# Causal attention in a decoder layer: where the mask of the row maxima is added, and the order within a third of a step

## The chip, the cores and the metric

One Trainium2 chip, and on it one core (core 0). The metric is the time on the device of one execution of the whole decoder layer, in microseconds (us). The kernel before took 3343.41 us (median of 3 runs, 3342.08 to 3344.5).

## What is computed

A post-norm decoder layer over 4 batches of 1024 rows of width 1024: a linear attention with a projection, then causal softmax attention (16 heads of 64) of the rows to a context of the same length, then a feed-forward mixture, each with a residual and a layer norm. The change lies in the softmax attention:

```
scores = jnp.einsum('bhqd,bhkd->bhqk', q, kj) * SCALE
causal = j0 + k_off > q_idx
scores = jnp.where(causal[None, None], -jnp.inf, scores)
chunk_max = scores.max(axis=-1, keepdims=True)
...
exp_c = jnp.exp(scores - new_m)
...
x = _layernorm(x + _L0_xattn_ref(x, ctx_2048, ctx_2048), axis=-1)
```

So each query row needs the maximum of its scores over the keys up to itself, the exponentials of the scores less that maximum, and the weighted sum of the values.

## The kernel before

The layer is a row of stages, each a block with one program per engine; `stage_attention` is the one that changes. It handles the 64 heads (4 batches x 16) one after the other; `heads` unrolls the first two and the last six, and loops over the rest in fours. The 1024 queries and 1024 keys of a head are 8 tiles of 128.

Scores are made twice. The first time (`maxima` on TensorE, L980) queries lie on partitions, so that VectorE can take the row maximum along the free axis; one product serves there where the second time takes two. It runs in 12 pieces, called slots 0 to 11, of 256 to 512 keys. 8 of the 12 touch the diagonal, and there a second product (L983), identity times `mask_q`, adds a large negative number above the diagonal. VectorE reduces each piece to one column (L1073), joins the pieces (`join_maxima`, L1080), TensorE transposes the 128 x 8 maxima (`transposed_maxima`, L991), VectorE turns them into a row to subtract (`shift_row`, L1088), and a DMA puts that row into `q_shift`. The second time (`scores`, two f32 products, L1001 and L1005, and for 8 of 12 pieces a mask product, L1007) keys lie on partitions and the shift is already in. ScalarE exponentiates (L930) and rounds to f16 (`w_hi`, L934), GpSimd makes the remainder (`w_lo`, L949), and TensorE multiplies both with the values (`values`, L1028 with w_hi and 195 columns, L1030 with w_lo and 130 columns), 36 pairs a head. `sum_parts` (VectorE, L1101) adds up column groups of the result, bank by bank, and `normalise` (L1110, L1113) divides.

The order is written out by hand. The period of a head has 4 steps (0 to 3), each of 3 thirds. A third of head h issues one piece of the scores of h, one piece of the maxima of the next head (steps 0 and 1: slots 6 to 11) or the one after that (steps 2 and 3: slots 0 to 5), and three pairs of value products of a step that lies 3 steps back. In the first third of step 2 the transposition stands behind the values.

Two buffers `ps_m` in PSUM hold the pieces of the maxima in turn; the transposed maxima count as slot 12 of their head. A product may start when VectorE has read the slot two before it:

```
M_SLOTS = len(m_pieces) + 1
...
pe.wait_ge(m_read, n * M_SLOTS + slot + 1)
if slot == 2 * EACH + 2 and not (h is first_head or h is second_head):
    pe.wait_ge(o_final, n - 1)
out, at = ps_m[(u * M_SLOTS + slot) % 2], i * P - first
```

`m_read` starts at 2. The wait for `o_final` at slot 8 is there since `normalise` borrows the buffer of slot 6 for its reciprocals.

## Time and profile before

| | us |
|---|---|
| median of the runs | 3343.41 |
| the profiled execution, its own time | 3339.53 |
| its span, first to last instruction | 3337.8 |
| PE busy in the span | 3165.9 (95%) |
| DVE busy | 1969.9 (59%) |
| POOL busy | 1373.8 (41%) |
| ACT busy | 1103.4 (33%) |
| DVE, reads of the maxima (L1073), 768 | 419.9 |
| the attention stage, first to last maxima product | 1613.0 to 2507.0 |
| mask products of the maxima (L983), 512 of them | 1614.0 to 2507.3 |

PE is TensorE's matmul, PEld its weight loads, DVE is VectorE, ACT ScalarE, POOL GpSimd. Shares of the span mix stages of different kinds; the attention stage is read by itself in the rows below. Durations of matmuls include their passage through the array and overlap the next one, so what a matmul costs is read from one start to the next. A weight load's row begins when the load begins.

### The profile page before, as it was taken

Reading aid. Unit: us, or ns where it says so; the run is one execution under the profiler, and the core shown is the slowest. Engines: PE = TensorE matmul, PEld = TensorE weight load, DVE = VectorE, ACT = ScalarE, POOL = GpSimd, SP = SyncE. Lnnn points to the kernel's source line nnn. Section 1 sums busy time; section 2 is a strip of 40 time slices with the busy share of each in tenths; the row PEclk is TensorE's granted clock in tenths of the full one; section 3 lists DMA queues with packets and bytes.
Section 4 is the critical chain, followed back from the end, with each engine's and each line's share of the span. In section 5 each row is a group of like instructions: output and inputs, shape, how many; then the busy total and the mean of one; then the engine's idle time right before and its main releaser. Section 6 shows DMA issues by size and latency. Waiting matters only on the chain. (4 is left out here: it accounts for less than half of the span.)

```text
span 3337.8 us, 56498 instructions
## 1 busy us (share of the span) xinstructions
PE 3165.9 (95%) x19456; PEld 2625.0 (79%) x19456; DVE 1969.9 (59%) x3292; ACT 1103.4 (33%) x1697; POOL 1373.8 (41%) x685
## 2 busy tenths in 40 slices
PE   6999999995999999999699999999997999999997
PEld 4888888874888888888477777777775888888886
DVE  4555555453333333333566666666664888888887
ACT  3322222223212212212377777777772000000000
POOL 2654555441223223222366666666663222222221
PEclk9999999996999999999799999999998999999998
DMA  6655545544333333332666666666677111111110
GB/s 213 217 214 214 213 180 208 202 168 157 121 126 113 107 126 113 107 126 89 150 162 161 161 158 159 157 157 158 158 185 288 57 69 63 69 63 69 63 69 38
DMA packets 261890, 469.52 MB, mean 141 GB/s; under 512 B 84048, under 2 KB 150224, under 8 KB 261584
## 3 DMA queue, kind: packets, MB, share of 16 engines
q1 hardware_dynamic: 185632, 400.17, 39.4%
q10 hardware_dynamic: 71600, 51.91, 4.7%
q0 software_dynamic: 4608, 16.78, 1.3%
q8 instruction: 30, 0.49, 0.1%
q14 instruction: 20, 0.16, 0.0%
HBM read 308.75 MB, written 159.78 MB: 140 GB/s over the span
## 5 line engine op out<-in xcount | busy, mean ns | idle before, releaser
L949 POOL TENSOR_TENSOR at_w_lo<-at_w_full,at_w_hi 128x1152 f16<-128x1152 f32 x256 | 609.9, 2382 | 321.6 <-ACT at_w_hi L934 319.7
L1073 DVE TENSOR_REDUCE at_mx<-at_ps_m 128x1 f32<-128x512 f32 (+3 forms) x768 | 419.9, 554 | 243.0 <-PE at_ps_m L983 138.7
L930 ACT ACTIVATE at_w_full<-at_ps_s 128x512 f32<-128x512 f32 (+3 forms) x768 | 372.1, 485 | 279.7 <-PE at_ps_s L1007 185.4
L1028 PE MATMUL at_ps_o<-at_v_parts,at_w_hi 128*128 128x195 bf16 x2304 | 409.5, 248 | 1.4 <-POOL at_w_lo L949 1.4
L1030 PE MATMUL at_ps_o<-at_v_parts,at_w_lo 128*128 128x130 bf16 x2304 | 387.3, 221 | 0.0
L980 PE MATMUL at_ps_m<-at_k_twice,at_q_split 128*128 128x512 f32 (+2 forms) x768 | 309.5, 405 | 24.8 <-DMA at_k_twice<-k_hi_d 21.6
L1001 PE MATMUL at_ps_s<-at_q_split,at_k_twice 128*128 128x512 f32 (+2 forms) x768 | 321.7, 419 | 0.4 <-ACT at_w_full L930 0.2
L71 PE MATMUL pr_ps_q<-pr_xt_hi,pr_w_hi 128*128 128x256 f32 x1024 | 294.1, 287 | 28.9 <-DVE pr_w_lo L718 28.8
L1420 DVE SCALAR_TENSOR_TENSOR ff_vx<-ff_h_x,ff_w 128x1024 bf16<-128x1024 f32 x256 | 315.2, 1231 | 4.5
L934 ACT ACTIVATE at_w_hi<-at_w_full 128x1152 f16<-128x1152 f32 x256 | 298.0, 1164 | 8.1
L72 PE MATMUL pr_ps_q<-pr_xt_lo,pr_w_hi 128*128 128x256 f32 x1024 | 291.5, 285 | 0.0
L73 PE MATMUL pr_ps_q<-pr_xt_hi,pr_w_lo 128*128 128x256 f32 x1024 | 291.4, 285 | 0.0
L1005 PE MATMUL at_ps_s<-at_q_shift,at_k_rest 128*128 128x512 f32 (+2 forms) x768 | 262.7, 342 | 1.7 <-DMA at_k_rest<-k_lo_d 1.7
L94 POOL TENSOR_TENSOR ff_mv<-ff_mv,ff_minus_half 128x1 f32<-128x1 f32 x64 | 94.2, 1472 | 395.3 <-DVE ff_mv L85 395.3
L1028 PEld LDWEIGHTS at_ps_o<-at_v_parts,at_w_hi 128*128 128x128 f16 x2304 | 225.7, 98 | 23.9 <-issue 8.8
L71 PE MATMUL pr_ps_o<-pr_w_hi,pr_y_hi 128*128 128x512 f32 x512 | 206.6, 404 | 32.3 <-DVE pr_y_lo L694 32.3
L1030 PEld LDWEIGHTS at_ps_o<-at_v_parts,at_w_lo 128*128 128x128 f16 x2304 | 225.2, 98 | 0.0
L71 PE MATMUL kv_ps_k<-kv_w_hi,kv_xt_hi 128*128 128x512 f32 x512 | 201.3, 393 | 23.6 <-DVE kv_w_lo L385 22.6
L71 PEld LDWEIGHTS pr_ps_q<-pr_xt_hi,pr_w_hi 128*128 128x128 f32 x1024 | 198.1, 193 | 31.0 <-issue 16.0
L71 PE MATMUL kv_ps_v<-kv_w_hi,kv_xt_hi 128*128 128x512 f32 x512 | 200.7, 392 | 8.8 <-DVE kv_w_lo L385 8.7
L71 PE MATMUL ff_ps_h<-ff_w_hi,ff_x2t_hi 128*128 128x512 f32 x512 | 204.0, 398 | 3.9 <-DVE ff_x2t_lo L1404 3.9
L73 PE MATMUL pr_ps_o<-pr_w_hi,pr_y_lo 128*128 128x512 f32 x512 | 205.2, 401 | 0.0
(153 smaller groups left out, 7325.1 us busy)
## 6 DMA issues: line engine op xcount, KB each, us to landing
at_k_twice<-k_hi_d SPq DMA_DIRECT2D x128, 256.0 KB, 5.4
v_parts_d<-kv_cv_parts SPq DMA_DIRECT2D x32, 780.0 KB, 6.8
at_v_parts<-v_parts_d SPq DMA_DIRECT2D x64, 390.0 KB, 3.2
kv_xt_raw<-in_x_t SPq DMA_DIRECT2D x32, 512.0 KB, 5.8
kv_w_raw<-in_ctx_t SPq DMA_DIRECT2D x32, 512.0 KB, 6.8
kv_w_raw<-in_ctx_v SPq DMA_DIRECT2D x32, 512.0 KB, 6.8
k_hi_d<-kv_ck_hi SPq DMA_DIRECT2D x32, 512.0 KB, 2.8
k_lo_d<-kv_ck_lo SPq DMA_DIRECT2D x32, 512.0 KB, 3.0
```

The costliest lines, as they stand in the source:

```text
L71: pe.matmul(out, lhs_hi, rhs_hi, start=first, stop=False)
L72: pe.matmul(out, lhs_hi, rhs_lo, start=False, stop=False)
L73: return pe.matmul(out, lhs_lo, rhs_hi, start=False, stop=last)
L930: act.activation(w_full[:, p, at + start:at + last], ps_s[slot % 2][:, start - first:last - first], ACT.Exp, scale=DH ** -0.5).then_inc(w_ ...
L934: act.activation(w_hi[:, p, :], w_full[:, p, :], ACT.Copy).then_inc(w_hi_ready, 1)
L949: pool.tensor_tensor(w_lo[:, p, :], w_full[:, p, :], w_hi[:, p, :], ALU.subtract).then_inc(w_lo_ready, 1)
L980: mm = pe.matmul(out[:, 0:last - first], q_split[:, a, i * P:(i + 1) * P], k_twice[:, a, first:last], start=True, stop=not diagonal)
L1001: pe.matmul(out, k_twice[:, a, keys], q_split[:, a, first:last], start=True, stop=False)
L1028: pe.matmul(o_tile(i, VCOLS), w_hi[:, p, at:at + P], v_parts[:, u, j, :], start=opens, stop=False, skip_group_check=True)
L1030: mm = pe.matmul(o_tile(i, VLESS), w_lo[:, p, at:at + P], v_parts[:, u, j, 0:VLESS], start=False, stop=j == min(i, TPB // 2), skip_group_c ...
L1073: dve.tensor_reduce(mx2[:, u, i, x:x + 1], ps_m[(u * M_SLOTS + slot) % 2][:, 0:min(last, (i + 1) * P) - first], AX_X, ALU.max).then_inc(m_ ...
L1420: dve.scalar_tensor_tensor(out=product, in0=h, scalar=0.0, in1=w2[:, k, :], op0=ALU.max, op1=ALU.mult, accum_out=logits[:, k:k + 1]).then_ ...
```

## The change

The mask of the maxima leaves TensorE. `mask_q` becomes 128 x 512 in f32, and for the 8 pieces at the diagonal VectorE adds it and takes the maximum in one instruction (`tensor_tensor_reduce`), which also writes the masked piece to a scratch tile; a wait for an older read and a step on a semaphore `gate` stand ahead of it. Within a third TensorE's order becomes maxima, scores, mask of the scores, values, where it was scores, mask of the scores, maxima, mask of the maxima, values. The transposition moves behind the first two score products of step 2, with a semaphore of its own. Of each pair of value products w_lo comes first. On VectorE `shift_row` comes right behind `join_maxima`, and three of the four `sum_parts` one place later. To make room in SBUF one buffer of the feed-forward stage moves from what is held through attention (`x2_rows`, 2 tiles to 1) to that stage's own memory (`h_x2`, 2 to 3).

```diff
--- before.py
+++ after.py
...
-        mask_q = c.sb("at_mask_q", [P, P], BF16)
+        mask_q = c.sb("at_mask_q", [P, BANK])
+        masked = c.sb("at_masked", [P, 2, BANK], BF16)
+        gate = c.sem("at_gate")
...
+        t_ready = c.sem("at_t_ready")
...
-                pool.affine_select(out=mask_q[:, :], in_=mask_q[:, :], pattern=[[-1, P]], compare_op=ALU.is_ge,
-                                   fill=MASKED, base=0, channel_multiplier=1).then_inc(consts, 1)
+                pool.affine_select(out=mask_q[:, :], in_=mask_q[:, :], pattern=[[-1, BANK]], compare_op=ALU.is_ge,
+                                   fill=MASKED, base=BANK - P, channel_multiplier=1).then_inc(consts, 1)
...
@@ -975,12 +978,9 @@
-                    out, at = ps_m[(u * M_SLOTS + slot) % 2], i * P - first
-                    diagonal = 0 <= at < last - first
+                    out = ps_m[(u * M_SLOTS + slot) % 2]
                     mm = pe.matmul(out[:, 0:last - first], q_split[:, a, i * P:(i + 1) * P],
-                                   k_twice[:, a, first:last], start=True, stop=not diagonal)
-                    if diagonal:
-                        mm = pe.matmul(out[:, at:at + P], ident16[:, :], mask_q[:, :], start=False, stop=True)
+                                   k_twice[:, a, first:last], start=True, stop=True)
                     mm.then_inc(m_ready, 1)
...
@@ -989,7 +989,7 @@
-                                 ).then_inc(m_ready, 1)
+                                 ).then_inc(t_ready, 1)
@@ -1003,10 +1003,14 @@
                     mm = pe.matmul(out, k_rest[:, u, keys], q_shift[:, u, first:last], start=False, stop=part > 0)
+                    if part > 0:
+                        mm.then_inc(s_ready, 1)
+
+                def mask_scores(h, p, x):
+                    j, part, first, last, _ = s_pieces[p][x]
                     if part == 0:
-                        mm = pe.matmul(ps_s[slot % 2][:, j * P - first:(j + 1) * P - first], ident16[:, :],
-                                       mask_k[:, :], start=False, stop=True)
-                    mm.then_inc(s_ready, 1)
+                        pe.matmul(ps_s[(p * EACH + x) % 2][:, j * P - first:(j + 1) * P - first], ident16[:, :],
+                                  mask_k[:, :], start=False, stop=True).then_inc(s_ready, 1)
...
@@ -1025,9 +1029,9 @@
-                        pe.matmul(o_tile(i, VCOLS), w_hi[:, p, at:at + P], v_parts[:, u, j, :],
+                        pe.matmul(o_tile(i, VLESS), w_lo[:, p, at:at + P], v_parts[:, u, j, 0:VLESS],
                                   start=opens, stop=False, skip_group_check=True)
-                        mm = pe.matmul(o_tile(i, VLESS), w_lo[:, p, at:at + P], v_parts[:, u, j, 0:VLESS],
+                        mm = pe.matmul(o_tile(i, VCOLS), w_hi[:, p, at:at + P], v_parts[:, u, j, :],
                                        start=False, stop=j == min(i, TPB // 2), skip_group_check=True)
...
@@ -1039,15 +1043,13 @@
                         for x in range(EACH):
-                            scores(h, p, x)
-                            if p == 2 and x == 0:
-                                if late:
-                                    values(*late, x)
-                                if after:
-                                    transposed_maxima(after)
                             if soon:
                                 maxima(soon, (p + 2) % STEPS * EACH + x)
-                            if late and not (p == 2 and x == 0):
+                            scores(h, p, x)
+                            if p == 2 and x == 0 and after:
+                                transposed_maxima(after)
+                            mask_scores(h, p, x)
+                            if late:
                                 values(*late, x)
...
@@ -1069,10 +1071,16 @@
-                    dve.wait_ge(m_ready, n * M_SLOTS + slot + 1)
-                    dve.tensor_reduce(mx2[:, u, i, x:x + 1],
-                                      ps_m[(u * M_SLOTS + slot) % 2][:, 0:min(last, (i + 1) * P) - first],
-                                      AX_X, ALU.max).then_inc(m_read, 1)
+                    dve.wait_ge(m_ready, n * len(m_pieces) + slot + 1)
+                    width = min(last, (i + 1) * P) - first
+                    found = ps_m[(u * M_SLOTS + slot) % 2][:, 0:width]
+                    if last > i * P:
+                        dve.wait_ge(m_read, n * M_SLOTS + slot + 1)
+                        dve.sem_inc(gate, 1)
+                        dve.tensor_tensor_reduce(masked[:, (u * M_SLOTS + slot) % 2, 0:width], found, mask_q[:, BANK - width:BANK], 1.0, -3.0e38,
+                                                 ALU.add, ALU.max, mx2[:, u, i, x:x + 1]).then_inc(m_read, 1)
+                    else:
+                        dve.tensor_reduce(mx2[:, u, i, x:x + 1], found, AX_X, ALU.max).then_inc(m_read, 1)
...
@@ -1082,7 +1090,7 @@
-                    dve.wait_ge(m_ready, n * M_SLOTS + M_SLOTS)
+                    dve.wait_ge(t_ready, n + 1)
...
@@ -1126,15 +1134,14 @@
                     if after:
                         join_maxima(after)
-                    if before:
-                        sum_parts(before, 1)
-                    if after:
                         shift_row(after)
                     for x in range(EACH):
                         if after2:
                             maxima(after2, x)
-                        if x < 2 and before:
-                            sum_parts(before, 2 + x)
+                        if x > 0 and before:
+                            sum_parts(before, x)
+                    if before:
+                        sum_parts(before, 3)
...
@@ -1484,7 +1491,7 @@
-        self.x2_rows = c.sb("ff_x2", [P, 2, D])
+        self.x2_rows = c.sb("ff_x2", [P, D])
```

What the program's order shows at three places, in one of the four copies of the period in the loop. TensorE, first third of step 2, before: the six value products, the transposition and then slot 0.

```order
L1028 MATMUL at_ps_o<-at_v_parts,at_w_hi 128x195 [waits at_w_lo_ready]
L1030 MATMUL at_ps_o<-at_v_parts,at_w_lo 128x130
L1028 MATMUL at_ps_o<-at_v_parts,at_w_hi 128x195
L1030 MATMUL at_ps_o<-at_v_parts,at_w_lo 128x130
L1028 MATMUL at_ps_o<-at_v_parts,at_w_hi 128x195
L1030 MATMUL at_ps_o<-at_v_parts,at_w_lo 128x130
L989 REGISTER_ALU
L990 REGISTER_ALU [waits at_m_done]
L991 MATMUL at_ps_m<-ident,at_mx 8x128 [waits at_m_read]
L973 ISA
L975 ISA [waits at_k_loaded0,at_q_loaded0]
L980 MATMUL at_ps_m<-at_k_twice,at_q_split 128x512 [waits at_m_read]
```

And now:

```order
L976 ISA
L978 ISA [waits at_k_loaded0,at_q_loaded0]
L982 MATMUL at_ps_m<-at_k_twice,at_q_split 128x512 [waits at_m_read]
L999 REGISTER_ALU
L1001 MATMUL at_ps_s<-at_q_split,at_k_twice 128x256 [waits at_w_full_ready]
L1005 MATMUL at_ps_s<-at_q_shift,at_k_rest 128x256
L990 REGISTER_ALU [waits at_m_done]
L991 MATMUL at_ps_m<-ident,at_mx 8x128 [waits at_m_read]
L1012 MATMUL at_ps_s<-at_mask_k,at_ident 128x128
L1025 REGISTER_ALU
L1032 MATMUL at_ps_o<-at_v_parts,at_w_lo 128x130 [waits at_w_lo_ready]
L1034 MATMUL at_ps_o<-at_v_parts,at_w_hi 128x195
```

Slot 0 (L982) now opens the third, and the transposition stands between the scores and their mask, ahead of the values.

TensorE, last third of step 3, before: scores, their mask, slot 5 and its mask, then the values.

```order
L999 REGISTER_ALU
L1001 MATMUL at_ps_s<-at_q_split,at_k_twice 128x512 [waits at_w_full_ready]
L1005 MATMUL at_ps_s<-at_q_shift,at_k_rest 128x512
L1007 MATMUL at_ps_s<-at_mask_k,at_ident 128x128
L975 REGISTER_ALU
L980 MATMUL at_ps_m<-at_k_twice,at_q_split 128x256 [waits at_m_read]
L983 MATMUL at_ps_m<-at_mask_q,at_ident 128x128
L1026 REGISTER_ALU
L1028 MATMUL at_ps_o<-at_v_parts,at_w_hi 128x195 [waits at_o_copied]
L1030 MATMUL at_ps_o<-at_v_parts,at_w_lo 128x130
```

And now:

```order
L978 REGISTER_ALU
L982 MATMUL at_ps_m<-at_k_twice,at_q_split 128x256 [waits at_m_read]
L999 REGISTER_ALU
L1001 MATMUL at_ps_s<-at_q_split,at_k_twice 128x512 [waits at_w_full_ready]
L1005 MATMUL at_ps_s<-at_q_shift,at_k_rest 128x512
L1012 MATMUL at_ps_s<-at_mask_k,at_ident 128x128
L1030 REGISTER_ALU
L1032 MATMUL at_ps_o<-at_v_parts,at_w_lo 128x130 [waits at_o_copied]
L1034 MATMUL at_ps_o<-at_v_parts,at_w_hi 128x195
```

The three f32 products stand together, one mask product is left, and w_lo (L1032) comes before w_hi (L1034).

VectorE, end of step 1 to the start of step 2, before: the reads of slots 10 and 11, the join, a sum of parts, the shift row.

```order
L1072 REGISTER_ALU
L1073 TENSOR_REDUCE at_mx<-at_ps_m 128x1 [waits at_m_ready]
L1072 REGISTER_ALU
L1073 TENSOR_REDUCE at_mx<-at_ps_m 128x1 [waits at_m_ready]
L1079 REGISTER_ALU
L1080 TENSOR_REDUCE at_mx<-at_mx 128x8 [waits at_m_read]
L1097 REGISTER_ALU
L1101 TENSOR_REDUCE at_o_raw<-at_ps_o 128x130 [waits at_o_ready]
L1085 REGISTER_ALU
L1087 ISA [waits at_m_ready]
L1088 TENSOR_SCALAR at_minus_max<-at_ps_m 8x128 [waits at_shift_loaded1]
```

And now, from slot 11 on (the masked read is shown as ISA with two rows, the second the accumulator's):

```order
L1074 REGISTER_ALU
L1078 REGISTER_ALU [waits at_m_ready]
L1080 ISA at_masked,at_mx<-at_ps_m,at_mask_q 128x384 [waits at_m_read]
L1080 ISA at_mx 128x1
L1087 REGISTER_ALU
L1088 TENSOR_REDUCE at_mx<-at_mx 128x8 [waits at_m_read]
L1093 REGISTER_ALU
L1095 ISA [waits at_t_ready]
L1096 TENSOR_SCALAR at_minus_max<-at_ps_m 8x128 [waits at_shift_loaded1]
L1074 ISA [waits at_m_done]
L1083 TENSOR_REDUCE at_mx<-at_ps_m 128x1 [waits at_m_ready]
```

The sum of parts (L1101) has gone from between the join and the shift row, and the masked read has two register steps ahead of it.

## Rows read from the trace of the kernel before

**Rows 1.** Stretches: us; busy us of PE, PEld, DVE, ACT, POOL; clock; DMA; GB/s.
```profile
1700.00:1800.00 100.00, 99.75 (x887) 79.36 (x886) 68.08 (x142) 72.05 (x114) 67.08 (x29) 1.00 0.66 160
...
2300.00:2400.00 100.00, 99.75 (x886) 79.30 (x884) 68.39 (x143) 71.99 (x114) 66.72 (x29) 1.00 0.63 157
```

**Rows 2.** Waits, 1700 to 2400 us: who, for whom, total us, times, longest.
```profile
DVE at_mx L1073 <- PE at_ps_m L983: 107.2, 198, 0.8
```

**Rows 3.** Time line, PE, a third of step 3: start us, duration us, instruction.
```profile
2006.28 0.23 PE L1007 MATMUL at_ps_s<-at_mask_k,at_ident 128*128 128x128 bf16 x1
2006.32 0.36 PE L980 MATMUL at_ps_m<-at_k_twice,at_q_split 128*128 128x256 f32 x1
2006.52 0.23 PE L983 MATMUL at_ps_m<-at_mask_q,at_ident 128*128 128x128 bf16 x1
2006.59 0.25 PE L1028 MATMUL at_ps_o<-at_v_parts,at_w_hi 128*128 128x195 bf16 x1
2006.67 0.22 PE L1030 MATMUL at_ps_o<-at_v_parts,at_w_lo 128*128 128x130 bf16 x1
2006.73 0.25 PE L1028 MATMUL at_ps_o<-at_v_parts,at_w_hi 128*128 128x195 bf16 x1
```

**Rows 4.** The same view, a third whose scores have no mask.
```profile
2008.86 0.28 PE L980 MATMUL at_ps_m<-at_k_twice,at_q_split 128*128 128x256 f32 x1
2008.98 0.23 PE L983 MATMUL at_ps_m<-at_mask_q,at_ident 128*128 128x128 bf16 x1
```

**Rows 5.** Time line of the weight loads (PEld) where that third ends.
```profile
2006.96 0.19 PEld L1001 LDWEIGHTS at_ps_s<-at_q_split,at_k_twice 128*128 128x128 f32 x1
2007.07 0.19 PEld L1005 LDWEIGHTS at_ps_s<-at_q_shift,at_k_rest 128*128 128x128 f32 x1
```

**Rows 6.** Time line of PE: slot 6 in one head and four later.
```profile
2007.58 0.48 PE L980 MATMUL at_ps_m<-at_k_twice,at_q_split 128*128 128x512 f32 x1
...
2064.05 0.48 PE L980 MATMUL at_ps_m<-at_k_twice,at_q_split 128*128 128x512 f32 x1
```

**Rows 7.** Time lines of DVE, PE and PEld, slots 6 to 8.
```profile
2008.10 0.69 DVE L1073 TENSOR_REDUCE at_mx<-at_ps_m 128x1 f32<-128x512 f32 x1 [1.02 <-PE at_ps_m L980]
...
2009.07 0.69 DVE L1113 TENSOR_TENSOR at_o_sum<-at_o_raw,at_ps_m 128x512 f32<-128x512 f32 x1
...
2009.77 0.23 PE L1007 MATMUL at_ps_s<-at_mask_k,at_ident 128*128 128x128 bf16 x1
...
2009.87 0.19 PEld L980 LDWEIGHTS at_ps_m<-at_k_twice,at_q_split 128*128 128x128 f32 x1
```

**Rows 8.** Time line of PE: starts of step 1's last third and the next.
```profile
2012.96 0.36 PE L1001 MATMUL at_ps_s<-at_q_split,at_k_twice 128*128 128x256 f32 x1
...
2014.05 0.36 PE L1001 MATMUL at_ps_s<-at_q_split,at_k_twice 128*128 128x256 f32 x1
```

**Rows 9.** Time line of DVE: normalisation in the next head.
```profile
2022.84 0.21 DVE L1110 RECIPROCAL at_ps_m<-at_o_raw 128x8 f32<-128x8 f32 x1
2023.18 0.69 DVE L1113 TENSOR_TENSOR at_o_sum<-at_o_raw,at_ps_m 128x512 f32<-128x512 f32 x1
```

**Rows 10.** Time lines of DVE, PEld and PE at the first two transpositions.
```profile
1623.09 0.28 DVE L1088 TENSOR_SCALAR at_minus_max<-at_ps_m 8x128 fp32r<-8x128 f32 x1 [0.47 <-PE at_ps_m L991]
...
1623.42 0.29 PEld L980 LDWEIGHTS at_ps_m<-at_k_twice,at_q_split 128*128 128x128 f32 x1 [0.39 <-DVE at_minus_max L1088]
...
1634.52 0.27 PE L991 MATMUL at_ps_m<-ident,at_mx 128*8 128x128 f32 x1 [0.50 <-DVE at_mx L1080]
...
1634.83 0.28 DVE L1088 TENSOR_SCALAR at_minus_max<-at_ps_m 8x128 fp32r<-8x128 f32 x1 [0.37 <-PE at_ps_m L991]
```

**Rows 11.** Time line of DVE in the feed-forward stage: an instruction with accumulator.
```profile
2904.56 1.22 DVE L1420 SCALAR_TENSOR_TENSOR ff_vx<-ff_h_x,ff_w 128x1024 bf16<-128x1024 f32 x1
2905.71 0.08 DVE L1420 DVE_READ_ACCUMULATOR ff_vx<-ff_h_x,ff_w 128x1 f32 x1
2905.83 1.22 DVE L1420 SCALAR_TENSOR_TENSOR ff_vx<-ff_h_x,ff_w 128x1024 bf16<-128x1024 f32 x1
```

More of the change, by code:

```diff
@@ L884, in first_rows_ahead @@
                     sp.dma_start(ahead.x1_rows[:, :], x1[0:P, :]).then_inc(ahead.x1_loaded, 16)
-                    sp.dma_start(ahead.x2_rows[:, 0, :].rearrange("p (h d) -> p h d", h=H),
+                    sp.dma_start(ahead.x2_rows[:, :].rearrange("p (h d) -> p h d", h=H),
                                  attn.rearrange("(t p) (h d) -> t p h d", p=P, d=DH)[0]
@@ L1174, in stage_ffn @@
         u_hi, u_lo = c.sb("ff_u_hi", [P, RC, D], F32R), c.sb("ff_u_lo", [P, RC, D], F32R)
-        h_x2 = c.sb("ff_h_x2", [P, 2, D])
+        h_x2 = c.sb("ff_h_x2", [P, 3, D])
         w2 = c.sb("ff_w2", [P, K, D])
@@ L1181, in stage_ffn @@
         h = h_x2[:, 0, :]
-        x2 = [x2_rows[:, 0, :], x2_rows[:, 1, :], h_x2[:, 1, :]]
+        x2 = [x2_rows[:, :], h_x2[:, 1, :], h_x2[:, 2, :]]
         vx = c.sb("ff_vx", [P, KR])
```

## Prediction

> **What bounds the kernel now.** I read the busy time by stretches first. In the attention stage TensorE is busy 99.75 of 100 us at the full granted clock, VectorE 68 [rows 1]; ScalarE (72) and GpSimd (67) have as much room. Then the list of waits for 1700 to 2400 us: VectorE waits for TensorE (107.2 us in 198 waits on the mask product alone [rows 2]), and no wait of TensorE for another engine is listed. So TensorE's own instruction stream sets the time of a head, and what VectorE does is hidden until TensorE must wait for it. A head takes 14.12 us: the product of slot 6 starts at 2007.58 and, four heads on, at 2064.05 [rows 6], so 56.47 / 4. Some 62 of the 64 heads run the full pattern (the last two compute no maxima for a later head).
>
> A busy TensorE is not TensorE at its peak, so I priced everything from start to start in the time line, not by durations. In one third of a step [rows 3] a value product with w_hi takes 0.08 us (2006.59 to 2006.67) and one with w_lo 0.06 (2006.67 to 2006.73). When an f32 product follows, its weights begin to load only as the last w_lo product begins, at 2006.96, and the next weights follow at 2007.07 [rows 5]: 0.11 us instead of 0.06. A short product cannot cover an f32 weight load, and this decides what the reordering is worth.
>
> **What TensorE saves, per head.**
> (a) The 8 products that add the maxima's mask go: 0.07 us from 2006.52 to 2006.59 [rows 3]; the rounded rows alternate between 0.06 and 0.07, so 0.065 x 8 = 0.52.
> (b) The 8 products that add the scores' mask stay, but a bf16 product follows them instead of the f32 product of the maxima. Mask and a 256-column maxima product now take 0.24 us together (2006.28 to 2006.52 [rows 3]); the same maxima product behind an f32 product takes 0.12 (2008.86 to 2008.98 [rows 4]). The mask costs 0.12 where it stands, and like (a) 0.065 where it will stand: 0.055 x 8 = 0.44.
> (c) In the value products w_lo now comes first, so the longer w_hi stands in front of the f32 load. The last pair costs 0.08 + 0.11 today and 0.06 + 0.11 then, 0.02 to 0.03 less: 0.025 in each of 12 thirds, 0.30.
> Together 1.26; fewer changes between f32 and bf16 can add about 0.1 (within rounding), so I take 1.3, with 1.26 and 1.42 as ends.
>
> The Trainium skill, "TensorE: Matmul & The Clock Gate", section "Step-by-step: what each phase is for", says that the next tile's weights load while this tile's product runs. Taken as a full cover, that rule would make (b) and (c) worth nothing and leave (a) alone. The rows speak against full cover: the load starts with the product in front, but is 0.05 us longer than a w_lo product [rows 5]. The rule is a rival below.
>
> **What VectorE pays.** The 8 masked reads of a head become a sum with the mask and a maximum in one instruction, with an accumulator read behind it. For the first part the nearest row is a two-input instruction over 512 elements at 0.69 us, as long as the plain reduction over 512 [rows 7]; that is also the low end. For the accumulator: an instruction of this kind starts at 2904.56, its accumulator read at 2905.71, the next at 2905.83 [rows 11], so 1.27 instead of 1.22 us when someone waits, and 0.12 of VectorE's time. The high end is a sum and a reduction one after the other, 0.69 + 0.69 for 512. I take the low end, because the accumulating row over 1024 elements takes 1.22 us and so shows one pass. VectorE now works 0.683 x 14.12 = 9.6 us a head [rows 1]; 8 x 0.12 makes it 10.6, still far below TensorE.
>
> **Two waits that TensorE gets.** Both lie in step 2 and come from having two PSUM buffers for the maxima.
> (d) Slot 0 of the head after next now opens the first third of step 2, one third behind slot 11, and reuses its buffer; before, the scores, the values and the transposition lay between. The third from slot 11 on takes 2014.05 - 2012.96 = 1.09 today [rows 8] and, less its two masks' share and (c) (0.065 + 0.055 + 0.025), 0.94. Slot 0's weight load would be due 0.03 before that, 0.91 after slot 11's start. The chain against it: product to VectorE 0.52 for 512 columns (2007.58 [rows 6] to 2008.10 [rows 7]), 0.05 less for 384; the masked read has a semaphore step in front of it, for which I take the 0.13 from a reciprocal's end (2022.84 + 0.21) to 2023.18 [rows 9], an instruction with such a step ahead of it, less a plain release of 0.05 (1623.09 + 0.28 to 1623.42 [rows 10]), 0.08; the read 0.55 and its accumulator 0.05; release 0.05. Sum 1.20, so TensorE stands 0.3.
> (e) Slot 1 reuses the buffer of the transposed maxima. From the transposition to VectorE's shift row 0.31 (1634.52 to 1634.83 [rows 10]), the shift row 0.28, release 0.05: 0.64. TensorE's own work from there to slot 1's weight load is the transposition (0.08), the mask (0.07) and five value products (0.34): 0.49. It stands 0.15.
> (f) Slot 8 waits for the normalisation, as now: the mask product starts at 2009.77, the weight load behind it only at 2009.87, 0.11 after the end of VectorE's 2009.07 + 0.69 [rows 7]. Chain and TensorE's work shrink alike, so I set zero.
> (g) VectorE does the second sum of parts later, behind slot 1; its bank opens a step later, so nothing waits. The longer masks in SBUF and the moved rows of the feed-forward stage change no instruction there: zero, covered by nothing and needing nothing. In the 18 maxima ahead of the first head, removed products and longer reads cancel within 2 us.
> For (d) and (e) the ends are zero, if TensorE's queue hides the releases, and twice 0.45, if the semaphore steps cost more on each link.
>
> **Sum.** 1.3 - 0.45 = 0.85 us a head, x 62 = 53 us, and the first heads' rounding. The profiled execution took 3339.5 us (span 3337.8), which would become 3286.5; the median of the runs is 3343.4, 3.9 above it, so on that scale I predict **3290 us**.
>
> **Rivals.**
> 1. No new wait: slots 0 and 1 find their buffers read. For it: in the trace VectorE idles ahead of most reads of maxima [rows 2]. Against: the chain in (d) is made of measured links. It gives 1.42 x 62 = 88: 3255 us. Chance 0.18.
> 2. Waits twice as long, 0.9: 1.26 - 0.9 = 0.36, x 62 = 22: 3321 us. For it: each masked read has more semaphore steps than any read today. Against: VectorE has 13.3 - 10.6 = 2.7 us a head to spare at the new pace. Chance 0.20.
> 3. Every weight load is covered by whatever product stands in front: only (a) counts, 0.52 - 0.45 = 0.07, x 62 = 4: 3339 us. This is what the section named under (c) would lead to. Against it stand [rows 3, 5]. Chance 0.05.
> 4. Slower: the masked read makes two passes and VectorE becomes the bound. Place: the 8 masked reads; price: about 0.5 us each at a mean width of 352, 10.6 + 4 = 14.6 us a head, +0.5 x 62 = 31: 3374 us. It decides from 0.44 extra each ((14.12 - 10.6) / 8). Against: [rows 11]. Chance 0.05.
> That the mask stays on TensorE is excluded: the product is gone from its order.
>
> **How the numbers follow.** The forecast, with waits of 0.2 to 0.7 and savings of 1.26 to 1.42 (35 to 75 us off, 3268 to 3308), has 0.52. The range 3252 to 3325 holds it and rivals 1 and 2, leaving out 3 and 4 (0.10) and their likes. About 0.2% (6.7 us) is what a measurement can tell from no change: faster 0.88 (forecast, 1, most of 2), same 0.06 (mostly 3), slower 0.06 (4).
>
> **What would show it.** Right: no maxima mask row on TensorE; heads 13.1 to 13.4 us apart; TensorE waiting for VectorE at slot 0 of step 2 by about 0.3 us and at slot 1 by about 0.15; masked reads of 512 near 0.69 us with a row of 0.08 behind each. (b) and (c) are wrong if mask and last value product keep their spacing. The prediction is wrong if VectorE is busy over 95% of the stretch (rival 4), if no such waits appear (rival 1), or if the gain lies outside attention.

## The result and the profile after

The changed kernel took 3298.74 us (median of 4 runs, 3292.8 to 3304.02), the kernel before 3343.32 us beside it: ratio 0.9862, 95% interval 0.9841 to 0.9884, so 44.6 us less. The forecast was 3290 in a range of 3252 to 3325. The profiled execution took 3298.08 us (span 3296.4).

The stretches of the profile after, with the columns of [rows 1]:

```profile
1700.00:1800.00 100.00, 98.78 (x881) 78.67 (x878) 71.68 (x210) 74.94 (x121) 71.98 (x31) 1.00 0.67 167
2300.00:2400.00 100.00, 98.80 (x882) 78.97 (x880) 72.04 (x210) 75.22 (x122) 71.62 (x30) 1.00 0.66 166
```

TensorE is busy 1.0 us less in 100 than before; VectorE, ScalarE and GpSimd work more in each 100 us, since more heads pass in them. The waits of 1700 to 2400 us in the profile after (who, for whom: total us, times, longest):

```profile
PEld at_ps_m L982 <- DVE at_mx L1080: 19.1, 52, 0.4
...
PE at_ps_m L982 <- DVE at_mx L1080: 8.4, 52, 0.2
PEld at_ps_m L982 <- DVE at_minus_max L1096: 7.5, 39, 0.2
```

These are waits of TensorE for VectorE, of which before had none, in some 52 heads: 52 of one kind and 39, three heads of four, of the other. The time line of TensorE in the profile after (start us, duration us, instruction):

```profile
2000.38 0.42 PE L982 MATMUL at_ps_m<-at_k_twice,at_q_split 128*128 128x384 f32 x1
...
2001.29 0.25 PE L1034 MATMUL at_ps_o<-at_v_parts,at_w_hi 128*128 128x195 bf16 x1
2001.70 0.50 PE L982 MATMUL at_ps_m<-at_k_twice,at_q_split 128*128 128x512 f32 x1 [0.16 <-DVE at_mx L1080]
...
2002.27 0.27 PE L991 MATMUL at_ps_m<-ident,at_mx 128*8 128x128 f32 x1
...
2002.77 0.24 PE L1034 MATMUL at_ps_o<-at_v_parts,at_w_hi 128*128 128x195 bf16 x1
2002.91 0.50 PE L982 MATMUL at_ps_m<-at_k_twice,at_q_split 128*128 128x512 f32 x1
...
2007.04 0.25 PE L1034 MATMUL at_ps_o<-at_v_parts,at_w_hi 128*128 128x195 bf16 x1
2007.07 0.36 PE L982 MATMUL at_ps_m<-at_k_twice,at_q_split 128*128 128x256 f32 x1
2007.27 0.39 PE L1001 MATMUL at_ps_s<-at_q_split,at_k_twice 128*128 128x512 f32 x1
2007.50 0.40 PE L1005 MATMUL at_ps_s<-at_q_shift,at_k_rest 128*128 128x512 f32 x1
2007.74 0.23 PE L1012 MATMUL at_ps_s<-at_mask_k,at_ident 128*128 128x128 bf16 x1
2007.80 0.22 PE L1032 MATMUL at_ps_o<-at_v_parts,at_w_lo 128*128 128x130 bf16 x1
...
2008.17 0.48 PE L982 MATMUL at_ps_m<-at_k_twice,at_q_split 128*128 128x512 f32 x1
...
2021.47 0.48 PE L982 MATMUL at_ps_m<-at_k_twice,at_q_split 128*128 128x512 f32 x1
```

Read it from start to start. A free maxima product begins 0.03 us after the last w_hi (2007.04 to 2007.07). At slot 0 that distance is 0.41 (2001.29 to 2001.70), so TensorE stands 0.38; at slot 1 it is 0.14 here, 0.21 in the mean of the heads. The head shown is the short one of four: the row of maxima (L1096) begins 0.30 or 0.31 us after the transposition in one head of four, 0.40 or 0.41 in the other three, and slot 1 starts 0.05 or 0.06 behind the row's end in all of them. A third with a mask takes 1.10 us (2007.07 to 2008.17), and slot 6 comes back after 13.30 us (2008.17 to 2021.47; over four heads 13.35, against 14.12 in [rows 6]). VectorE ahead of the same slot 0:

```profile
1999.96 0.69 DVE L1080 CUSTOM_DVE_ANT_0 at_masked<-at_ps_m,at_mask_q 128x512 bf16<-128x512 f32 x1 [0.92 <-PE at_ps_m L982]
2000.58 0.08 DVE L1080 DVE_READ_ACCUMULATOR2_ANT at_mx<- 128x1 f32 x1
2001.07 0.56 DVE L1080 CUSTOM_DVE_ANT_0 at_masked<-at_ps_m,at_mask_q 128x384 bf16<-128x384 f32 x1 [0.41 <-PE at_ps_m L982]
2001.56 0.09 DVE L1080 DVE_READ_ACCUMULATOR2_ANT at_mx<- 128x1 f32 x1
2001.68 0.17 DVE L1088 TENSOR_REDUCE at_mx<-at_mx 128x8 f32<-128x16 f32 x1
2002.57 0.28 DVE L1096 TENSOR_SCALAR at_minus_max<-at_ps_m 8x128 fp32r<-8x128 f32 x1 [0.73 <-PE at_ps_m L991]
```

The masked read of 512 lasts 0.69 us, as the plain one does in [rows 7]. Its accumulator row of 0.08 starts before the read's row is over and ends 0.01 behind it. The chain to slot 0 runs from slot 11's start at 2000.38: read at 2001.07, accumulator at 2001.56, over at 2001.65, slot 0 at 2001.70.

**Where the time went.** From the start of the first maxima product to that of the last value product the attention stage took 918.8 us before (1613.0 to 2531.8) and 882.3 after (1607.2 to 2489.5), 36.5 less, though 62 x 0.77 is 48. The rest is lost in the last heads. Transpositions that lay 13.2 to 13.5 us apart lie 16.89 apart once, and from the last one to the last value product pass 30.7 us, 23.2 before; together 11. The feed-forward stage is about as long as before (806.1 and 806.9). The last head's scores in TensorE's time line, and the stretch around them:

```profile
2470.79 0.77 PE L1005 MATMUL at_ps_s<-at_q_shift,at_k_rest 128*128 128x512 f32 x1 [6.17 <-DMA at_q_shift<-at_minus_max]
```

```profile
2460.00:2480.00 20.00, 13.68 (x107) 10.60 (x107) 3.16 (x6) 9.95 (x16) 9.35 (x4) 0.74 1.03 348
```

Two things fall together: the loads of the last heads land late while the DMA engines move 348 GB/s, and the granted clock is 0.74 in the mean of the stretch. The clock fell during the wait: it was still 1.00 from 2464 to 2466 us, when TensorE went idle, was 0.50 (1.2 GHz, the lower of its two levels) from 2468 on, and stayed there until some time after 2476, though TensorE worked again from 2470.79. The f32 product shown lasts 0.77 us in it, 0.40 at the full clock (2007.50 above). So some 6 us of work behind the wait went at half the clock, by estimate another 3 us lost.

The stage ahead of attention ended 5.8 us sooner than before, where no instruction was changed. The spans differ by 41.4 us (36.5 and 5.8, less the 0.8 of the feed-forward stage, rounded), and these 5.8 are not known to be the change's doing. In the ten experiments below attention began between 1609.8 and 1619.4 us with the same instructions ahead of it; totals therefore carry several us that the edits didn't make, and the distance between heads is the better measure.

### The profile page after: what moved, and what is told of

Its sections match the earlier page's. It is cut to its first block and busy times, and to the rows that moved or that the text cites. A ratio compares the mean times of both kernels' runs of the same rounds, so it can differ in the third digit from the quotient of the medians.

```text
span 3296.4 us, 56890 instructions
## 1 busy us (share of the span) xinstructions
PE 3109.4 (94%) x18944; PEld 2580.5 (78%) x18944; DVE 1972.2 (60%) x3804; ACT 1095.4 (33%) x1697; POOL 1373.9 (42%) x685
## 5 line engine op out<-in xcount | busy, mean ns | idle before, releaser
L933 ACT ACTIVATE at_w_full<-at_ps_s 128x512 f32<-128x512 f32 (+3 forms) x768 | 364.8, 486 | 251.3 <-PE at_ps_s L1012 170.8
L1034 PE MATMUL at_ps_o<-at_v_parts,at_w_hi 128*128 128x195 bf16 x2304 | 410.0, 248 | 0.0
L1032 PE MATMUL at_ps_o<-at_v_parts,at_w_lo 128*128 128x130 bf16 x2304 | 391.8, 223 | 1.4 <-POOL at_w_lo L952 1.4
L982 PE MATMUL at_ps_m<-at_k_twice,at_q_split 128*128 128x512 f32 (+2 forms) x768 | 332.6, 435 | 36.0 <-DMA at_k_twice<-k_hi_d 21.9
L1080 DVE CUSTOM_DVE_ANT_0 at_masked<-at_ps_m,at_mask_q 128x384 bf16<-128x384 f32 (+3 forms) x512 | 267.5, 523 | 129.8 <-PE at_ps_m L982 92.5
L1001 PE MATMUL at_ps_s<-at_q_split,at_k_twice 128*128 128x512 f32 (+2 forms) x768 | 265.9, 346 | 0.3 <-ACT at_w_full L933 0.3
L1032 PEld LDWEIGHTS at_ps_o<-at_v_parts,at_w_lo 128*128 128x128 f16 x2304 | 220.7, 98 | 57.2 <-issue 52.2
L1034 PEld LDWEIGHTS at_ps_o<-at_v_parts,at_w_hi 128*128 128x128 f16 x2304 | 226.6, 98 | 0.1
L72 PE MATMUL ff_ps_h<-ff_w_lo,ff_x2t_hi 128*128 128x512 f32 x512 | 203.6, 398 | 0.0
```

The lines of the kernel that those rows point to most:

```text
L72: pe.matmul(out, lhs_hi, rhs_lo, start=False, stop=False)
L933: act.activation(w_full[:, p, at + start:at + last], ps_s[slot % 2][:, start - first:last - first], ACT.Exp, scale=DH ** -0.5).then_inc(w_ ...
L982: mm = pe.matmul(out[:, 0:last - first], q_split[:, a, i * P:(i + 1) * P], k_twice[:, a, first:last], start=True, stop=True)
L1001: pe.matmul(out, k_twice[:, a, keys], q_split[:, a, first:last], start=True, stop=False)
L1032: pe.matmul(o_tile(i, VLESS), w_lo[:, p, at:at + P], v_parts[:, u, j, 0:VLESS], start=opens, stop=False, skip_group_check=True)
L1034: mm = pe.matmul(o_tile(i, VCOLS), w_hi[:, p, at:at + P], v_parts[:, u, j, :], start=False, stop=j == min(i, TPB // 2), skip_group_check=True)
```

## The experiments

Each is timed in five rounds beside the kernel before (3343.9 us in the first four, 3342.7 in the next four, 3341.3 in the last two). "Heads apart" is the mean of four successive distances between transpositions. The waits are means over the heads between 1700 and 2300 us: the start of a product less the start of the one ahead of it, less the same distance where the pair is free (0.03 behind w_hi, 0.04 behind the scores' mask; for the transposition, and slot 0 behind it, the distance in before or that of the same scores product elsewhere).

| kernel | heads apart | transposition | slot 0 | slot 1 | slot 2 | slot 8 |
|---|---|---|---|---|---|---|
| before | 14.12 | 0 | 0 | 0 | 0 | 0.17 |
| changed | 13.35 | 0 | 0.38 | 0.18 | 0 | 0.12 |
| mask alone | 13.96 | 0.10 | 0.13 | 0 | 0 | 0.23 |
| bank by slot | 13.06 | 0.11 | 0 | 0.18 | 0 | 0.13 |
| one third later | 13.09 | 0 | 0 | 0 | 0.33 | 0.12 |
| and reciprocals in SBUF | 12.99 | 0 | 0 | 0 | 0.33 | 0 |
| transposition ahead of the scores | 12.65 | 0 | 0 | 0 | 0 | 0 |

**1. High weights first again.** Part (c) undone.

```
-  pe.matmul(o_tile(i, VLESS), w_lo[...], v_parts[...], start=opens, stop=False, ...)
-  mm = pe.matmul(o_tile(i, VCOLS), w_hi[...], v_parts[...], start=False, ...)
+  pe.matmul(o_tile(i, VCOLS), w_hi[...], v_parts[...], start=opens, stop=False, ...)
+  mm = pe.matmul(o_tile(i, VLESS), w_lo[...], v_parts[...], start=False, ...)
```

> The changed kernel with the high weights' product first again in every pair of the values (part (c) undone alone). Theory: a third's last product covers the weight load of the f32 product behind it only if it is long; undone, each of 12 thirds a head lasts 0.02 to 0.03 us longer, so 0.30 us a head and 19 us in all: about 3317 us, heads 13.65 apart instead of 13.35. Rival (every weight load is covered by whatever product runs): no difference, 3298 us, heads 13.35 apart.

Measured: 3313.79 us (ratio 0.9906, 0.9887 to 0.9925), heads 13.58 apart. So (c) is worth 0.23 us a head, and the theory holds, with one thing that it left out. From the first value product of a third to the next maxima product the time line shows 0.026 to 0.028 us more in nine of the 12 thirds, as priced; in the two ahead of slots 0 and 1 nothing, and in the one ahead of slot 8 0.024 less. Those three end with TensorE waiting, and time saved ahead of a wait only makes the wait longer.

**2. The maxima's mask alone.** The changed kernel with before's order on TensorE and VectorE and high weights first.

```
   for x in range(EACH):
-      if soon: maxima(soon, ...)
       scores(h, p, x); mask_scores(h, p, x)
+      if p == 2 and x == 0: values(...); transposed_maxima(after)
+      if soon: maxima(soon, ...)
```

> The kernel before with only the maxima's mask moved to VectorE; scores, their mask, maxima, and high before low weights stay in the order of before. Theory (a): eight mask products of 0.065 us a head go, 0.52 us x 62 = 32 us: about 3311 us, heads 13.6 apart, and no wait at the first maxima of a head, whose place behind the transposed maxima is that of before. Rival 1 (the weight load behind the maxima is uncovered now, since the f32 product of the maxima itself stands ahead of the values): less, 3320 to 3335. Rival 2 (the order is what the time was gained by): near 3340.

Measured: 3337.73 us (0.9982, 0.9969 to 0.9996), heads 13.96 apart. The theory's 32 us were 6. Eight products of 0.065 did go; here is what came back, in TensorE's and then in VectorE's time line of this run:

```profile
2007.14 0.40 PE L982 MATMUL at_ps_m<-at_k_twice,at_q_split 128*128 128x512 f32 x1
2007.38 0.26 PE L1032 MATMUL at_ps_o<-at_v_parts,at_w_hi 128*128 128x195 bf16 x1
2007.48 0.22 PE L1034 MATMUL at_ps_o<-at_v_parts,at_w_lo 128*128 128x130 bf16 x1
...
2009.59 0.22 PE L1034 MATMUL at_ps_o<-at_v_parts,at_w_lo 128*128 128x130 bf16 x1
2009.75 0.27 PE L991 MATMUL at_ps_m<-ident,at_mx 128*8 128x128 f32 x1
2009.97 0.49 PE L982 MATMUL at_ps_m<-at_k_twice,at_q_split 128*128 128x512 f32 x1
```

```profile
2008.85 0.56 DVE L1083 CUSTOM_DVE_ANT_0 at_masked<-at_ps_m,at_mask_q 128x384 bf16<-128x384 f32 x1 [0.32 <-PE at_ps_m L982]
2009.33 0.08 DVE L1083 DVE_READ_ACCUMULATOR2_ANT at_mx<- 128x1 f32 x1
2009.45 0.17 DVE L1091 TENSOR_REDUCE at_mx<-at_mx 128x8 f32<-128x16 f32 x1
```

The masked read of slot 11 takes no longer than the plain one did (0.56 us), but it begins 0.70 us after the start of its product (2008.15 to 2008.85), where the plain one came 0.53 after it, with the mask product between. So the join begins late, at 2009.45, and the transposition, which needs its result, starts at 2009.75: 0.16 behind the last value product where before it was 0.06. Slot 0 follows 0.25 behind it in the mean, where it was 0.13; why is not shown. Together that is 0.23 us a head. The first w_hi product behind the f32 product takes 0.095 in the mean (2007.38 to 2007.48 here), not 0.083 as behind a mask product: 8 x 0.012 = 0.09. Slot 8 waits 0.06 more. 0.52 - 0.23 - 0.09 - 0.06 = 0.14; the heads show 0.16. In this order the late read meets TensorE at the transposition, a place where no wait had been named.

**3. Bank by slot.** Slot 0 no longer follows slot 11 into its bank; the transposed maxima do.

```
-  out = ps_m[(u * M_SLOTS + slot) % 2]
+  out = ps_m[slot % 2]
...
-  pe.wait_ge(m_read, n * M_SLOTS + slot + 1)
+  if slot > 0: pe.wait_ge(m_read, n * M_SLOTS + slot + 1)
+  elif h is not first_head: pe.wait_ge(m_read, n * M_SLOTS)
...
-  pe.transpose(ps_m[(u * M_SLOTS + slot) % 2][0:TPB, 0:P], ...)
+  pe.transpose(ps_m[1][0:TPB, 0:P], ...)
```

> The changed kernel with the bank of the maxima's products set by the slot of the head alone, so that the first product of a head goes to the bank that the last but one product of the head ahead left, and the transposed maxima to the bank of the last one, where they wait for the join of its read anyway. Nothing is computed otherwise. Theory: the 0.38 us that TensorE stands still ahead of each head's first maxima goes and nothing takes its place: 62 x 0.38 = 24 us less than the changed kernel, about 3275 us, heads 12.97 apart. Rival: VectorE is what is late there, and the wait moves to the second product of the head (behind the row of maxima), which grows from 0.15 to 0.5 us: 3290 to 3300 us, heads 13.3 apart.

Measured: 3281.86 us (0.9816, 0.9796 to 0.9836), heads 13.06 apart, 17 us less than the changed kernel. Theory and rival each had a part. TensorE, then VectorE:

```profile
2002.57 0.28 PE L1008 MATMUL at_ps_s<-at_q_shift,at_k_rest 128*128 128x256 f32 x1
2002.80 0.27 PE L994 MATMUL at_ps_m<-ident,at_mx 128*8 128x128 f32 x1
...
2003.31 0.24 PE L1037 MATMUL at_ps_o<-at_v_parts,at_w_hi 128*128 128x195 bf16 x1
2003.44 0.50 PE L985 MATMUL at_ps_m<-at_k_twice,at_q_split 128*128 128x512 f32 x1
```

```profile
2002.38 0.08 DVE L1083 DVE_READ_ACCUMULATOR2_ANT at_mx<- 128x1 f32 x1
2002.50 0.17 DVE L1091 TENSOR_REDUCE at_mx<-at_mx 128x8 f32<-128x16 f32 x1
```

The 0.38 at slot 0 went, but the transposition now comes 0.23 behind a product that takes 0.12 where nothing waits (2002.57 to 2002.80), because the join runs until 2002.67. So 0.11 came back, at the transposition and not at slot 1 as the rival said.

**4. Next head's loads first.**

```
+  if after: load_rest(after)
   if after3: load_wide(after3)
-  if after: load_rest(after)
```

> The changed kernel with the two loads of the next head's shifted queries and rest of the keys issued ahead of the four wide loads on SP's queue. Theory: in the last six heads, where the weights of the feed-forward stage are loaded too, the changed kernel's shorter heads leave these two loads late by 2 to 6 us a head; issued first they land in time, and 4 to 8 us of the last three heads come back: about 3292 us, with the wait of the scores' weights for them under 2 us in all. Rival: the transfers as a whole are what is late there (the rate is full), and the wait moves to the row of maxima or to the values: 3297 to 3300 us. Ahead of the last six heads nothing changes in either.

Measured: 3300.24 us (0.9866, 0.9845 to 0.9886), no gain. In the last heads of its profile no product waits for the rest of the keys any more (one weight load does, for 2.1 us; 8.7 in two waits in the profile after), but products wait 4.0 us in two waits for the row of maxima to land: the rival. Its attention stage is 8.1 us shorter than that of the profile after (874.2 and 882.3). But the profiles of experiments 1 and 3, with the loads in their old order, show about as much waiting (4.2 and 3.8 us), so with one profile each it is not shown that the new order earned this.

**5. The transposition one third later,** in the bank that slot 0 has left, on top of the third.

```
-  if p == 2 and x == 0 and after: transposed_maxima(after)
+  if p == 2 and x == 1 and after: transposed_maxima(after, after2)
```

> The kernel with the bank by slot, and the transposition of the maxima one third later (behind the scores of the second third of the step, in the bank that the first maxima of the next head have left; VectorE takes the row behind its read of those). Theory: VectorE's read and join of a head's last maxima are what TensorE was early for, at the first maxima (0.38 us), then, once that was free, at the transposition (0.11 us), and behind it at the second maxima (0.18 us); one third, about 1.1 us, is more than all of it, so the last two go as well: 0.29 us a head less than the kernel with the bank by slot, heads 12.77 apart, 18 us less: about 3264 us; if the row's read is late for the third maxima by up to 0.1 us, 12.87 apart and 3270. Rival (VectorE is busy enough by itself to hold the head up, so any place gives a wait): 13.0 apart or more, 3278 us or more.

Measured: 3282.32 us (0.9831, 0.9812 to 0.9851), heads 13.09 apart: the rival's number, by another mechanism. No wait is left at the transposition or at slots 0 and 1, and one came at slot 2 (TensorE's time line):

```profile
2004.38 0.27 PE L994 MATMUL at_ps_m<-ident,at_mx 128*8 128x128 f32 x1
...
2004.83 0.25 PE L1037 MATMUL at_ps_o<-at_v_parts,at_w_hi 128*128 128x195 bf16 x1
2005.12 0.36 PE L985 MATMUL at_ps_m<-at_k_twice,at_q_split 128*128 128x256 f32 x1
```

and VectorE's:

```profile
2004.69 0.28 DVE L1099 TENSOR_SCALAR at_minus_max<-at_ps_m 8x128 fp32r<-8x128 f32 x1 [0.86 <-PE at_ps_m L994]
```

VectorE was idle for 0.86 us when the transposition released it, so it isn't VectorE's load that holds the head up. From the transposition's start to the next product in its bank 0.74 us pass, of which TensorE has work for 0.48 (0.45 to the last w_hi, and 0.03). In the other three heads of four, whose row begins 0.41 after the transposition and not 0.31, 0.83 pass. The profile puts the rest down to no releaser. That it is the row which slot 2 waits for is shown by two things: the product starts 0.14 or 0.15 behind the row's end in every head, early row or late, and in experiment 9 only the transposition moves and the wait goes.

**6. Reciprocals in SBUF,** on top of the fifth: `inverse` is a buffer of its own, and slot 8's wait for `o_final` goes.

> As the run before it in this call, and the reciprocals of a head's sums stand in a small buffer of their own in SBUF instead of the bank that the ninth maxima of a head go to, so those wait no longer for the normalised output of an earlier head. Theory: the 0.12 to 0.15 us ahead of the ninth maxima of each head go: 8 us less than the run before it, heads 12.65 apart, about 3256 us. Rival (the reads behind the normalising on VectorE are late themselves): under 2 us, and a wait of the same length at the tenth maxima.

Measured: 3281.59 us (0.9819, 0.9803 to 0.9835). The wait at slot 8 is gone and heads are 12.99 apart, 0.10 less; the totals can't tell that from the run before.

**7. Early loads spread,** on the changed kernel.

```
-  AHEAD_ORDER = ((0,), (1,), (2,), (3, 4, 5), (6, 7, 8), (9, 10, 11))
+  AHEAD_ORDER = ((0, 1), (2, 3), (4,), (5,), (6,), (7, 8), (9, 10), (11,))
...
-  if isinstance(n, int) and n >= HEADS - 6: ...
+  if isinstance(n, int) and (n < 2 or n >= HEADS - 6): ...
```

> The changed kernel with the early loads of the feed-forward weights spread otherwise: two pieces in each of the first two heads, and 1, 1, 1, 2, 2, 1 in the last six where there were 1, 1, 1, 3, 3, 3. Theory: the loads of the shifted queries and of the rest of the keys stand behind those pieces in the last three heads, and the shorter heads no longer hide them; with fewer pieces the waits there (4 to 11 us in the profiles so far) fall under 1 us, each of the last heads is as long as the ones before: 3 to 8 us less, 3291 to 3296 us. Rival: what is late there is something else (the row of maxima's own landing), and the waits stay over 4 us; or the first heads lose as much as the last ones give.

Measured: 3303.33 us (0.9883, 0.9868 to 0.9898; 3293.3 to 3306.2), no gain in time. In its profile (span 3291.5) the last heads are 13.22, 13.29 and 12.76 apart, 21.8 us follow the last transposition, and TensorE waits for no load there: the place is what the theory said, and these heads take 12.5 us less than in the profile after. But the second half of the rival holds in part: two of the first heads lie 19.20 us apart, 13.40 in the changed kernel, since the row of maxima now lands late there:

```profile
1653.79 0.79 PE L1005 MATMUL at_ps_s<-at_q_shift,at_k_rest 128*128 128x512 f32 x1 [3.21 <-DMA at_q_shift<-at_minus_max]
```

The wait of 3.2 us costs 5.8, as the granted clock falls to 0.50 behind it until about 1659 us. The attention stage is 7.0 us shorter in this profile than in the profile after (875.3 and 882.3); the totals, in which the start of attention moves by more than that, don't show it.

**8. All parts together** (5, 6 and 7).

> All of it together: bank by slot, transposition one third later, reciprocals in SBUF, early loads spread. Theory: the parts add, since each is a wait of TensorE alone: 3256 less 3 to 8 us, 3248 to 3253 us, heads 12.65 apart with TensorE at work over 99% of a steady stretch. Rival: with shorter heads another engine or the transfers become the bound in the steady heads, and ScalarE or VectorE over 80% busy shows as waits of TensorE for the weights: 3260 us or more.

Measured: 3280.21 us (0.9811, 0.9795 to 0.9827), the rival's number, but not its mechanism: VectorE is 73% busy between 1700 and 2300 us, ScalarE 77%, and the 0.33 at slot 2 stayed. The spread loads cost again: two of the first heads lie 19.13 apart, and in the last ones products wait 3.3 us for loads.

**9. The transposition ahead of the scores,** on top of the eighth.

```
+  if p == 2 and x == 1 and after: transposed_maxima(after, after2)
   scores(h, p, x)
-  if p == 2 and x == 1 and after: transposed_maxima(after, after2)
```

> The kernel with all of the last call's parts, and the transposition ahead of the second third's scores instead of behind them. In the last call the 0.29 us of waits at the transposition and the second maxima went, and 0.33 us came at the third maxima, whose bank the row had not left yet: from the transposition's start to that product about 1.0 us passed. Theory: transposition, VectorE's row and the two signals between take about 1.0 us as one chain whatever stands around it, and two f32 products more in between (0.5 us) hide it: no wait at the third maxima, 0.2 to 0.3 us a head less (a part of it paid by the weight load of the scores behind the short transposition, up to 0.1), heads 12.7 to 12.8 apart where they are 12.99: 12 to 18 us less than the kernel of all parts, about 3265 us. Rival (the transposition waits now for the first maxima's read, which has 0.5 us less): the wait is at the transposition again, heads 12.95 or more apart, 3276 us or more.

Measured: 3266.73 us (0.9777, 0.9761 to 0.9793), the fastest kernel of the study. Its first stretch and TensorE's time line:

```profile
1700.00:1800.00 100.00, 100.00 (x926) 81.67 (x924) 75.42 (x223) 78.56 (x127) 78.00 (x32) 1.00 0.72 179
```

```profile
1999.54 0.27 PE L993 MATMUL at_ps_m<-ident,at_mx 128*8 128x128 f32 x1
1999.57 0.48 PE L1003 MATMUL at_ps_s<-at_q_split,at_k_twice 128*128 128x512 f32 x1
...
2000.47 0.25 PE L1036 MATMUL at_ps_o<-at_v_parts,at_w_hi 128*128 128x195 bf16 x1
2000.50 0.36 PE L984 MATMUL at_ps_m<-at_k_twice,at_q_split 128*128 128x256 f32 x1
```

Slot 2 stands 0.03 behind the last w_hi; TensorE is busy 600.00 of the 600 us from 1700 to 2300, and heads are 12.65 apart. Two of the first heads are still 15.93 apart. The changed kernel's 13.35 less its three waits (0.38 + 0.18 + 0.12) is 12.67. The theory's chain of 1.0 us was too long, though: in experiment 5 it is 0.74 to 0.84, and here 0.96 us of work lie in its way (1999.54 to 2000.50).

**10. The scores' mask behind the maxima,** in the kernel before: part (b) alone.

```
   scores(h, p, x)
-  (mask product inside scores)
   if soon: maxima(soon, ...)
+  if not (p == 2 and x == 0): mask_scores(h, p, x)
```

> The kernel before, with the scores' mask product moved behind the maxima's f32 product in every third but the one of the transposition; all mask products stay, on TensorE, and VectorE does what it did. This is part (b) alone, without a new wait: in seven thirds a head the f32 product of the maxima stands behind a long f32 product, and its weight load is covered; what then stands behind it, a bf16 product, has a short load. Theory: 0.055 (the prediction's price) to 0.09 us in each of the seven, 0.39 to 0.63 us a head, 24 to 39 us in all: 3304 to 3319 us, heads 13.5 to 13.75 apart where they were 14.12, no wait of TensorE. Rival (weight loads are covered whatever stands ahead, and the two mask products cost the same in any place): 3343 us, 14.1 apart.

Measured: 3313.95 us (0.9915, 0.99 to 0.993), heads 13.63 apart. So this order is worth 0.49 us a head, in the middle of the theory's range. TensorE's time line of this run:

```profile
2009.27 0.33 PE L1005 MATMUL at_ps_s<-at_q_shift,at_k_rest 128*128 128x384 f32 x1
2009.44 0.40 PE L980 MATMUL at_ps_m<-at_k_twice,at_q_split 128*128 128x512 f32 x1
2009.68 0.23 PE L1012 MATMUL at_ps_s<-at_mask_k,at_ident 128*128 128x128 bf16 x1
2009.75 0.25 PE L1032 MATMUL at_ps_o<-at_v_parts,at_w_hi 128*128 128x195 bf16 x1
```

Maxima and mask take 0.31 us (2009.44 to 2009.75). In before's order, mask first, the same two take 0.36 in the mean (0.04 and 0.32), and the w_hi behind them 0.012 more. Six of the seven thirds are 0.067 to 0.078 shorter each, 0.44 together. The seventh, which holds the wait at slot 8, is no shorter. The last 0.06 comes at slot 0, which follows 0.07 behind the transposition instead of 0.13; that was not in the theory, and its cause is not shown.

## Why the prediction came out as it did

- **TensorE bound by its own stream; priced from start to start.** Right. With all waits taken out (experiment 9) the stretch shows TensorE busy 100.00 of 100 us, and the heads are closer by just the waits that went.
- **(a) 0.52.** The eight rows are gone. By itself (experiment 2) it was worth only 0.16, for the waits that came back. Beside the new order, whose waits at slots 0 and 1 are (d) and (e), I count it in full; no run shows that apart.
- **(b) 0.44.** 0.49 by itself (experiment 10): 0.07 and not 0.055 in a third, but in six thirds and not eight, and 0.06 that was not foreseen. In the third of the transposition the mask stood ahead of value products already, and in that of slot 8 the wait took the gain. That the sum came so near is in part luck.
- **(c) 0.30.** 0.23 (experiment 1): the price of a third was right, but three of the 12 thirds end with a wait and bring nothing. The three terms make 1.24 where 1.26 was the lower end and 1.3 was taken.
- **The weight loads.** The row [rows 5] on which (b) and (c) rest held up: an f32 weight load that starts with a short product outlasts it (0.11 us to the next load, where a w_lo product takes 0.06). Experiments 1 and 10 measured 15 and 27 us, so rival 3 falls. By the rule of the Trainium skill, "TensorE: Matmul & The Clock Gate", "Step-by-step: what each phase is for", taken as full cover, both would have been worth nothing. The same page of the Trainium skill, in "Weight-path perf modes — Fast Weight Load (FWL) and DoubleRow", says that the fast load of 128 weights is for types other than FP32. The trace agrees: weight-load rows of 0.19 us for f32 and 0.10 for the 16-bit types.
- **The masked read.** Right: 0.69 for 512, one pass. The 0.12 put down for each accumulator read was too much, as its row lies almost wholly under the read's: VectorE works 0.717 x 13.35 = 9.6 us a head as before, not 10.6. Rival 4 falls: VectorE is 72% busy.
- **(d) 0.30.** The place was right, the size low: 0.38 in the mean. From slot 11's start to slot 0's I had 1.20 less 0.91; the chain measured 1.32 (2000.38 to 2001.70), the difference ahead of the read, which began 0.69 after the product and not 0.55. So what was too small is the 0.08 taken for the masked read's semaphore step.
- **(e) 0.15.** 0.18 in the mean: the 0.31 from the transposition to the shift row, read in [rows 10], holds for one head of four, and 0.41 for the others.
- **(f) zero.** Slot 8 waits 0.12 where it waited 0.17, a gain of 0.05.
- **The sum.** 1.24 - 0.38 - 0.18 + 0.05 = 0.73; the heads show 0.77, the forecast had 0.85. Over 62 heads 0.77 is 48 us, 5 fewer than forecast.
- **(g) and the rest "zero, and the first heads' rounding".** The maxima ahead of the first head cost nothing, as set down: the third transposition comes 34.6 us after the first maxima product before and 34.5 after. But this step failed for the last heads, which weren't looked at. Each of the last three loads three pieces of the feed-forward weights beside its own rows, and at the new pace the rows land late: products wait 8.1 us for them in the profile after, about 4 in experiments 1, 3 and 4. With the half clock behind the longest wait the last heads cost 11 us. Experiment 7, which moves those loads, removes the waits there and brings one to the first heads.
- **The total.** 48 less 11 is 37, and attention took 36.5 us less: some 16 short of the 53 forecast. That the spans differ by 41.4 and the medians by 44.6 (interval 39 to 53), nearer to the forecast, is luck as far as it comes from the earlier start of attention, 5.8 us in the profile.
- Rivals 1 and 2 were bounds of the same sum: no new wait needs a different order (experiment 9 shows what it is worth), and the waits came to 0.56, between 0.45 and 0.9.

What stays open: why attention began 1607 to 1619 us into the runs with the same code ahead of it; why a masked read begins so late after its product; and why the shift row follows the transposition by 0.31 us in one copy of the period and by 0.41 in the other three.

## What to carry to other kernels

Where one engine bounds a kernel through its own instruction stream, price each move from the start of one instruction to the start of the next, with the neighbour on both sides: the same mask product was worth 0.06 or 0.12 us by what stood next to it. Time that is saved ahead of a wait is not saved: the wait takes it. When an edit lengthens a step of the engine that was hidden, follow the chain around a double buffer to its next user; the wait that one removes there tends to come back at the next link, and it takes a place with enough work in between (here 0.74 to 0.84 us from transposition to reuse) to be rid of it. And look at the first and last passes apart from the steady ones: they may carry other transfers, and a wait of 3 to 6 us there was followed by 5 to 6 us at half the granted clock.

## What was not expected of the hardware

In experiment 5 the transposition of 128 x 8, VectorE's row from it and the two signals take 0.74 us from start to reuse of the bank in one head of four and 0.83 in the others, although VectorE stood idle. In the shorter case 0.31 and 0.28 of it are as in [rows 10]; from the row's end (2004.97) to the product it is 0.15, where slot 1 of the changed kernel starts 0.05 behind the row. Two waits stand in front of the product in experiment 5; that they make the difference is not shown. The masked read of 384 columns in front of the join begins 0.64 to 0.70 us after the start of its product in every version that has it, the plain one 0.53, though a mask product stands between. A w_hi product (195 columns, 16 bits) right behind an f32 product takes 0.095 us to the next start, 0.083 behind a mask product.
